# Two binarized depthwise convolutions: transfers by pairs, a ring of bands, the means between conv0's halves

**Profiler page.** One profiled execution on the slowest core, in us unless ns is written; L12 is line 12 of the kernel. 1 busy time (PEld: TensorE's weight loads), 2 busy tenths in 40 slices (PEclk: granted clock), 3 DMA queues, 4 the chain that ended last, 5 costly groups with the idle time before them and its releaser, 6 DMA issues.

```text
span 234.5 us, 5183 instructions; the slowest of 8 cores (229.9 to 234.5 us)
## 1 busy us (share of the span) xinstructions
PE 179.6 (77%) x1666; PEld 165.5 (71%) x1666; DVE 183.8 (78%) x305; ACT 150.7 (64%) x287; POOL 47.8 (20%) x75
## 2 busy tenths in 40 slices
PE   6036768800099998889999999999999899999951
PEld 6035757800088888888888888888888888888840
DVE  6912289900059999999999999999999999999881
ACT  0053798000948888888888888888888888855300
POOL 8920012000111121211111111112222211111000
PEclk9755879975559999999999999999999999999985
DMA  3499999999999889999999999998984444444444
GB/s 80 107 214 248 232 249 165 133 209 213 205 262 259 335 264 327 314 371 263 363 322 299 362 279 374 261 336 260 304 291 154 150 154 150 149 139 144 140 138 137
DMA packets 8377, 54.86 MB, mean 234 GB/s; under 512 B 1322, under 2 KB 1770, under 8 KB 6754
## 3 DMA queue, kind: packets, MB, share of 16 engines
q1 hardware_dynamic: 8206, 54.51, 81.4%
q10 hardware_dynamic: 144, 0.01, 0.0%
HBM read 28.19 MB, written 26.31 MB: 232 GB/s over the span
## 4 chain that ended last, share of the span: by engine, by line
PE 40%; issue 16%; DMA 14%; ACT 13%; DVE 7%; SPq 3%; ACTq 2%; POOL 2%; POOLq 0%; DVEq 0%
PE slots L513 36%; DMA blocks<-x 13%; ACT unread L340 12%; PE slots L489 4%; POOL pair_sums L309 2%; DVE rows L204 2%; SPq L231 2%; DVE blocks L446 2%; DVE sum_rows L404 1%; ACT unread L328 1%; DMA row_taps<-k 1%; SPq L211 1%; DVE signs L437 1%; PE slots L472 1%; DVE row_taps L382 0%
## 5 line engine op out<-in xcount | busy, mean ns | idle before, releaser
L513 PE MATMUL slots<-signs,bands 113*128 113x224 bf16 x1536 | 162.4, 266 | 8.5 <-DVE signs L437 4.2
L513 PEld LDWEIGHTS slots<-signs,bands 113*128 113x128 fp8e4 x1536 | 149.6, 100 | 15.4 <-issue 9.6
L437 DVE SCALAR_TENSOR_TENSOR signs<-slots,means,blocks 112x448 bf16<-112x448 f32 x128 | 78.8, 680 | 3.8 <-DVE means L426 0.8
L340 ACT ACTIVATE unread<-slots 112x896 bf16<-112x896 f32 x64 | 58.0, 912 | 33.5 <-PE slots L513 33.5
L446 DVE TENSOR_TENSOR blocks<-blocks,slots 112x896 f32<-112x896 f32 x64 | 69.5, 1087 | 9.7 <-PE slots L513 6.7
L328 ACT ACTIVATE unread<-blocks 112x896 bf16<-112x896 f32 x64 | 60.1, 946 | 21.0 <-DMA blocks<-x 21.0
L296 POOL TENSOR_SCALAR signs<-compared 112x896 bf16<-112x896 bf16 x30 | 29.1, 968 | 100.3 <-ACT compared L350 100.3
L489 PEld LDWEIGHTS slots<-pair_sums,averager 112*112 112x112 f32 x64 | 9.1, 182 | 36.3 <-issue 36.2
L350 ACT ACTIVATE compared<-blocks,minus_means 112x896 bf16<-112x896 f32 x30 | 31.1, 1035 | 4.2 <-DVE minus_means L428 4.0
L489 PE MATMUL slots<-pair_sums,averager 112*112 112x4 f32 (+1 forms) x64 | 10.7, 238 | 29.7 <-POOL pair_sums L309 28.8
L309 POOL TENSOR_TENSOR pair_sums<-pair_sums,conv_sums 112x2 f32<-112x2 f32 x32 | 6.2, 195 | 74.1 <-ACT unread L340 74.1
(11 more groups left out here) (22 smaller groups left out, 27.1 us busy)
## 6 DMA issues: line engine op xcount, KB each, us to landing
out<-blocks SPq DMA_DIRECT2D x31, 784.0 KB, 9.2
blocks<-x SPq DMA_DIRECT2D x13, 1568.0 KB, 14.5
blocks<-x SPq DMA_DIRECT2D x12, 392.0 KB, 7.5
bands<-band_rows SPq DMA_DIRECT2D x4, 445.4 KB
out<-blocks SPq DMA_DIRECT2D x2, 392.0 KB, 3.1
bands<-band_rows SPq DMA_DIRECT2D x4, 148.7 KB
band_rows<-rows SPq DMA_DIRECT2D x1, 448.4 KB
band_rows<-rows SPq DMA_DIRECT2D x1, 152.2 KB
```

What stands on the lines that cost most here:

```text
L340: nc.scalar.activation(unread[1][:, i % RING, :, :], slot_of(i), ACT.Copy, accum_out=conv_sums[:, p % SUMS, i % PAIR:i % PAIR + 1]).then_i ...
L437: nc.vector.scalar_tensor_tensor(sign_of(1, i, channels), slot_of(i)[:, channels, :], mean1_of(i), item(i)[:, channels, :], ALU.add, ALU.i ...
L513: last = nc.tensor.matmul(slots[:, p % SLOTS, c, 0:PAIR * W], bands[:, at:at + M], signs[layer][:, p % RING, c, :, dx:dx + W], start=(laye ...
```

**Old kernel.**

- median of 3 runs: 233.83 us (233.81 to 234.96)
- the profiled execution: its own time, span of its slowest core: 236.04 us, 234.5 us
- TensorE matmuls, weight loads (they overlap): 179.6 us, 165.5 us
- VectorE: 183.8 us
- ScalarE: 150.7 us
- GpSimd: 47.8 us
- granted TensorE clock from 40 to 58 us, from 80 to 220 us: 0.76, 1.00
- DMA moved: 54.86 MB, mean 234 GB/s

**Computes.**

```python
def _L0_conv_ref(x, kernel):          # _L1_conv_ref is the same
    xq = ste_sign(x)                  # where(x >= 0, 1, -1)
    kq = ste_sign(kernel)
    ...
    return jax.lax.conv_general_dilated(xq, rhs, window_strides=(1, 1), padding='SAME', feature_group_count=C, ...)

def _gn(v, G=32, eps=1e-5):
    g = v.reshape(B_, H_, W_, G, C_ // G)
    m = jnp.mean(g, axis=(1, 2, 4), keepdims=True)
    s = jnp.var(g, axis=(1, 2, 4), keepdims=True)
    return ((g - m) / jnp.sqrt(s + eps)).reshape(v.shape)

x = x + _L0_conv_ref(_gn(x), L0_conv_kernel)
x = x + _L1_conv_ref(_gn(x), L1_conv_kernel)
```

**Modification.**

- Items are loaded and stored by pairs in 15 buffers of a pair; eight pairs are fetched at first (three of them item by item), and each store is followed by the load of the pair eight later, from the first pair on.
- Bands have a ring of two groups; those of the next group are stored and loaded during the pairs of the group before. The first group's loads are split over two queues, and the zeros behind the bands are set by GpSimd.
- TensorE's means come between the two halves of conv0.
- The signs of conv0 for the even item of a pair go from VectorE to GpSimd, in two passes: (x - mean) times 2^120, then clipped to -1 and 0.

```diff
-BLOCK = 4
-BUFFERS = 7
+BAND_RING = 2
+BUFFERS = 15
+FETCHED = 8
+SINGLE_PAIRS = 3
-WARM_UP = (40, 14, 4)
+PLACE_PAIR, STORE_ROWS_PAIR, LOAD_BANDS_PAIR = 0, 1, 3
+WARM_UP = (50, 14, 4)
...
+            load_item(0)
+            store_rows(0)
+            load_item(1)
+            sp.wait_ge(constants_set, CONSTANTS)
+            sp.wait_ge(rows_stored, DMA)
+            load_bands(sp, 0, slice(0, 2))
             sp.wait_ge(sum_rows_ready, 3)
-            load_sums(sp, FIRST_ROWS, BAND_ROWS, OTHERS_AT, other_sums)
-            sp.wait_ge(other_taps_placed, TAPS)
-            sp.dma_start(band_rows[:, FIRST_ROW_W:], rows[:, FIRST_ROW_W:].bitcast(BYTE)).then_inc(other_rows_stored, DMA)
-            for i in range(BEFORE_OTHERS, SINGLE):
-                load_first(i)
-            sp.wait_ge(other_rows_stored, DMA)
-            load_bands(sp, OTHERS_AT, BAND_W, other_bands)
-            for b in range(SINGLE_BLOCKS, BUFFERS):
-                load(b)
+            load_sums(sp, 0)
+            for i in range(PAIR, SINGLE):
+                load_item(i)
+            for p in range(SINGLE_PAIRS, FETCHED):
+                load(p)
             for p in range(PAIRS):
...
                     store(p, slice(0, GROUP))
-                b, q = divmod(p, BLOCK_PAIRS)
-                if q == BLOCK_PAIRS - 1 and b >= 1 and b - 1 + BUFFERS < BLOCKS:
-                    load(b - 1 + BUFFERS)
+                if p + FETCHED < PAIRS:
+                    load(p + FETCHED)
+                g = p // GROUP_PAIRS + 1
+                if g < GROUPS and p % GROUP_PAIRS == STORE_ROWS_PAIR:
+                    store_rows(g)
+                if g < GROUPS and p % GROUP_PAIRS == LOAD_BANDS_PAIR:
...
+                    load_bands(sp, g, slice(0, H // COPIES))
+                    load_sums(sp, g)
...
+            total(0)
+            for p in range(PAIRS - 1):
+                if p + SLOTS < PAIRS:
+                    even, odd = (p + SLOTS) * PAIR, (p + SLOTS) * PAIR + 1
+                    pool.wait_ge(minus_means_ready, p + 1)
...
+                    nc.gpsimd.tensor_scalar(steep[:, :, :], item(even), minus_mean0(even), STEEP,
+                                            ALU.add, ALU.mult).then_inc(steep_ready, 1)
+                    pool.wait_ge(conv0_ready, p + 1)
+                    pool.wait_ge(steep_ready, p + 1)
+                    clip0(even)
+                    pool.wait_ge(compared_ready, p + 1)
+                    clip0(odd)
+                total(p + 1)
...
                 for half in range(HALVES):
                     bit1(p, half)
-                if p + SLOTS < PAIRS:
-                    for i in range((p + SLOTS) * PAIR, (p + SLOTS + 1) * PAIR):
-                        if not by_scalar(i):
-                            sign0(i)
                 for half in range(HALVES):
                     add(p, half)
...
             for p in range(PAIRS):
-                conv(1, p)
+                conv(1, p, 0)
+                conv(1, p, 1)
+                if p + SLOTS < PAIRS:
+                    conv(0, p + SLOTS, 0)
                 if p + 1 < PAIRS:
-                    means(p + 1)
+                    bring_means(p + 1)
                 if p + SLOTS < PAIRS:
-                    conv(0, p + SLOTS)
+                    conv(0, p + SLOTS, 1)
```

More of the change, by code:

```diff
@@ L45 @@
 BAND_ROW = TAPS * PITCH
[L46 to L55, removed]
+GROUP_ROWS = GROUP * LAYERS
+GROUP_BANDS = GROUP_ROWS * BAND_ROW
+REGION = GROUP_BANDS + M - PITCH + 1
+ROW_W = M + REGION
+BAND_RING = 2
 COPIES = 28
-BUFFERS = 7
 PAIR = 2
 PAIRS = ITEMS // PAIR
-BLOCK_PAIRS = BLOCK // PAIR
+GROUP_PAIRS = N // PAIR
+BUFFERS = 15
+FETCHED = 8
+SINGLE_PAIRS = 3
+SINGLE = SINGLE_PAIRS * PAIR
 SLOTS = 2
@@ L77, with twice @@
 HALVED = 1
-CONSTANTS = 7
+CONSTANTS = 9
+FIRST_FILLS = 2
 DMA = 16
+STEEP = 2.0 ** 120
+def twice(half_word):
+    return float(np.array([half_word << 16 | half_word], np.uint32).view(np.float32)[0])
 def sign_conv_kernel(nc, x, k, out):
-    band_rows = nc.dram_tensor("band_rows", [COPIES, ROW_W], BYTE, kind="Internal").ap()
+    band_rows = nc.dram_tensor("band_rows", [COPIES, GROUPS, ROW_W], BYTE, kind="Internal").ap()
     with ExitStack() as ctx:
@@ L90, in sem @@
             return ctx.enter_context(nc.semaphore(name))
-        blocks = sb("blocks", [H, BUFFERS, BLOCK, GROUP, W], F32)
-        bands = sb("bands", [H + 1, BAND_W], FP8)
+        pairs = sb("pairs", [H, BUFFERS, PAIR, GROUP, W], F32)
+        bands = sb("bands", [H + 1, BAND_RING, REGION], FP8)
         signs = [sb(f"signs{layer}", [H + 1, RING, GROUP, PAIR, W + 2], BF16) for layer in range(LAYERS)]
@@ L100, in sign_conv_kernel @@
         compared = sb("compared", [H, GROUP, W], BF16)
+        steep = sb("steep", [H, GROUP, W], BF16)
         averager = sb("averager", [H, H], F32)
         idle = sb("idle", [H, M], BF16)
-        taps = sb("taps", [BAND_ROWS, TAPS, TAPS], F32)
-        row_taps = sb("row_taps", [COPIES, BAND_ROWS, TAPS, TAPS], F32)
+        probe = sb("probe", [H, 1], BF16)
+        row_taps = sb("row_taps", [COPIES, GROUPS, GROUP_ROWS, TAPS, TAPS], F32)
         rows = sb("rows", [COPIES, ROW_W], FP8)
-        zeros = sb("zeros", [1, GAP], FP8)
-        tap_sums = sb("tap_sums", [BAND_ROWS, 3, TAPS], F32)
-        sum_rows = sb("sum_rows", [BAND_ROWS, BAND_ROW + 1], FP8)
+        taps = sb("taps", [GROUPS * GROUP_ROWS, TAPS, TAPS], F32)
+        tap_sums = sb("tap_sums", [GROUPS * GROUP_ROWS, 3, TAPS], F32)
+        sum_rows = sb("sum_rows", [GROUPS * GROUP_ROWS, BAND_ROW + 1], FP8)
         slots = ctx.enter_context(nc.psum_tensor("slots", [M, SLOTS, GROUP, SLOT_PITCH], F32))
-        taps_loaded = sem("taps_loaded")
[L112 to L120, removed]
+        idle_set = sem("idle_set")
+        rows_cleared = sem("rows_cleared")
+        constants_set = sem("constants_set")
+        first_ones_set = sem("first_ones_set")
+        row_taps_loaded = sem("row_taps_loaded")
+        row_taps_signed = sem("row_taps_signed")
+        taps_placed = sem("taps_placed")
+        taps_loaded = sem("taps_loaded")
         taps_signed = sem("taps_signed")
@@ L123, in sign_conv_kernel @@
         sum_rows_ready = sem("sum_rows_ready")
[L124 to L130, removed]
+        rows_stored = sem("rows_stored")
+        bands_loaded = [sem(f"bands_loaded{g}") for g in range(GROUPS)]
         first_loaded = [sem(f"first_loaded{i}") for i in range(SINGLE)]
@@ L149, in pair @@
         def pair(p):
-            b, q = divmod(p, BLOCK_PAIRS)
-            return blocks[:, b % BUFFERS, q * PAIR:(q + 1) * PAIR, :, :]
+            return pairs[:, p % BUFFERS, :, :, :]
         def item(i):
-            return pair(i // PAIR)[:, i % PAIR, :, :]
+            return pairs[:, i // PAIR % BUFFERS, i % PAIR, :, :]
         def channels_of(half):
@@ L172, in mean1_of, with own_mean0, minus_mean0 @@
             return means[:, i // PAIR % SLOTS, i % PAIR:i % PAIR + 1]
[L174 to L178, removed]
+        def own_mean0(i):
+            return slots[0:H, i // PAIR, i % PAIR * BANK_CHANNELS, MEANS0_AT:MEANS0_AT + 1]
+        def minus_mean0(i):
+            return minus_means0[:, i // PAIR % SLOTS, i % PAIR:i % PAIR + 1]
         def image_sums(p):
@@ L185, in image_sum @@
             return image_sums(i // PAIR)[:, i % PAIR:i % PAIR + 1]
[L187 to L191, removed]
         def sign_of(layer, i, channels):
@@ L198, in halved, with place_taps, load_bands, load_sums @@
             return p >= PAIRS - HALVED
-        def place_taps(first, end, at, signal):
-            row = rows[:, M + at:M + at + (end - first) * BAND_ROW].rearrange("r (c d t) -> r c d t", d=TAPS, t=PITCH)
+        def place_taps(g):
+            row = rows[:, M:M + GROUP_BANDS].rearrange("r (c d t) -> r c d t", d=TAPS, t=PITCH)
             for dy in range(TAPS):
[L204 to L218, removed]
+                nc.vector.tensor_scalar(row[:, :, :, TAPS - 1 - dy], row_taps[:, g, :, dy, :],
+                                        -4.0, None, ALU.mult, saturate=False).then_inc(taps_placed, 1)
+        def load_bands(queue, g, parts):
+            for h in range(parts.start * COPIES, parts.stop * COPIES, COPIES):
+                src = bass.AP(band_rows.tensor, g * ROW_W + M + 1 - h, [[GROUPS * ROW_W - 1, COPIES], [1, REGION - 1]])
+                queue.dma_start(bands[h:h + COPIES, g % BAND_RING, 0:REGION - 1].bitcast(BYTE), src
+                                ).then_inc(bands_loaded[g], DMA)
+        def load_sums(queue, g):
+            queue.dma_start(bands[H:H + 1, g % BAND_RING, 0:GROUP_BANDS].bitcast(BYTE).rearrange("p (c t) -> p c t", c=GROUP_ROWS),
+                            sum_rows[g * GROUP_ROWS:(g + 1) * GROUP_ROWS, 0:BAND_ROW].bitcast(BYTE)
+                            ).then_inc(bands_loaded[g], DMA)
         block = ctx.enter_context(nc.Block())
@@ L256, in _, with load_item, load @@
-            sp.wait_ge(other_rows_stored, DMA)
```

(139 more changed lines are left out.)

116 lines of the change are left out of this document (40 added, 76 removed).

**Outcome.** Change in run time: -3.7%.

The changed kernel takes 225.75 us (median of 4 runs, 224.58 to 226.63) against 234.25 us for the kernel before in the same comparison: a ratio of 0.9631, with a 95% interval of 0.9575 to 0.9688. The profiled execution took 224.58 us, with a span of 222.9 us on its slowest core, where that of before had 234.5 us.

The account below looks back on a forecast made before the run. Bounds: ScalarE's load stall at the start and, after the change, the steady loop through the means. 233.8 - 20.3 (stall) + 1.5 (left) + 14 (steps) = 229.0, with conv0 1.5 us earlier 227.5 us; range 219 to 235 us.

Parts of the forecast that it names:

- The stall: ScalarE's 18.29 us wait for a load at the start, with slow steps behind: costs 20.3 us, of which 1.5 us stays.
- The step: Steady step, means between conv0's halves: grows from 5.60 to 5.94 or some 6.05 us; 0.45 us on 31 steps, 14 us.
- The sign off VectorE: Steady step: taking conv0's even-item sign from VectorE doesn't shorten the loop from means to next means.
- The way to a slower end: GpSimd's float32 pass takes twice its bfloat16 pass, conv0 waits for signs: step 6.4 us, kernel 238 us; slower overall 0.18.
- The start: Start of the kernel: conv0 may begin some 1.5 us earlier without the load of zeros.
- The sum: Whole kernel: 233.8 - 20.3 + 1.5 + 14 = 229.0 us, then 227.5 us with the earlier conv0.

**Why the prediction was right in its time and its mechanism.**

**The main cause.** The kernel became faster because the transfers at the start were put in another order and size: the bands of three groups no longer stand ahead of the fourth block, and ScalarE's stall of 18.3 us at 40 us is gone. The transfers, the ring of bands and the earlier start alone, with the means and the signs as before, gave 216.76 us against 235.56 us. What each of these three is worth by itself was not run. The change then gave back more than half of that: with the means between conv0's halves its steady step is 5.95 us in place of 5.60 us, and with the means moved back ahead of conv0, and nothing else, the changed kernel took 212.13 us.

**The stall.** Forecast: the stall and the slow steps behind it cost 20.3 us, of which 1.5 us would stay. The slow steps show in the kernel before: from 50 to 58.6 us TensorE had no work and a granted clock of 0.50, the lower of its two levels (1.2 of 2.4 GHz), and the 48 matmuls of the step behind took 7.44 us in place of 4.80 us. In the changed kernel the first two steps took 6.53 and 6.18 us where a steady one takes 5.95 us, so 0.8 us stayed. That the place of the bands made most of it was shown in the kernel before: with the store of the later bands' rows and the bands put behind two block loads, and nothing else, it fell by 4.8%, to 224.49 us. That order also had the late block issued 8.0 us earlier and with fewer blocks beside it. Against the depth of the fetch alone as the cause stands one run: fetching 14 pairs ahead in the changed kernel, in place of eight, brought no such stall of ScalarE back, but another of TensorE, 17.9 us for bands that were issued too late, and 243.1 us.

**The step.** Forecast: with half of conv0 to cover the road from the means to the signs, the step becomes 5.94 to 6.05 us. It is 5.95 us in the traced step and 5.99 us on average, and the waits are the ones named: 0.69 us for the signs of conv1 and 0.16 us for the addition. Two terms of it were off in opposite ways, which is luck: from the means to the first sign 0.99 us was taken from the old rows, and 0.71 us came (152.10 - 151.39 us), so conv1 starts 2.13 us after the means and not 2.34 us; conv1 and the wait for the addition behind it then took 2.66 us (156.18 - 153.52 us) and not the 2.5 us counted. On 31 steps 14 us were forecast; 0.35 us on each are 10.9 us. The old step is not a bound of the changed kernel, though: with the means ahead of conv0 it would have been 5.52 us, so the price of the means' place is 0.47 us a step and not the 0.35 us that the two traces show.

**The sign off VectorE.** Forecast: it doesn't shorten the loop. Right: with the even item's sign of conv0 put back on VectorE, alone, the changed kernel took 227.34 us, 0.965 of the time before against 0.963. VectorE had 0.39 us to spare ahead of the addition, and 0.68 us of sign cost 0.1 us there. The forecast would have been too simple for the other order: with the means ahead of conv0, the move is worth 4.6 us (216.76 to 212.13 us), and VectorE was busy 95.6% of the steady stretch with the sign and 87.0% without it.

**GpSimd.** The way to a slower end was a float32 pass of GpSimd at twice the time of its bfloat16 one, 1.9 us, and 238 us. It took 1.01 us against 0.95 us, and GpSimd's sum lay ready 1.92 us before the means took it.

**The start.** The term most out of size: 1.5 us was forecast for loads of zeros that go, and the first means copy came 4.0 us earlier (25.47 in place of 29.50 us). The first conv0, in the kernel before and after:

```profile
20.42 4.64 PE L513 MATMUL slots<-signs,bands 113*128 113x224 bf16 x24 [1.89 <-DMA bands<-zeros]
...
16.21 4.64 PE L496 MATMUL slots<-signs,bands 113*128 113x224 bf16 x24 [3.79 <-DMA bands<-sum_rows]
```

It waited for the zeros last, and no longer does. But the rows of the first bands were also stored earlier (issued at 4.69 us in place of 7.78 us) and their loads split over two queues, and no run parts these, so the cause of the 4.0 us stays open.

**The sum.** The forecast of 227.5 us lies nearer to the measured 225.75 us than its terms do. Between the two profiled executions the span fell by 11.6 us, where the sum took off 6.3 us: the steps cost some 3 us less than forecast, the start gave 2.5 us more and the stall nearly 1 us more, and the end behind the last means, which the sum left unchanged, became 1.3 us longer. The medians lie only 8.5 us apart, and which part of the kernel makes that difference no profile shows. That the forecast came within 2 us is in part luck.

**What to carry to other kernels.**

Bytes that are needed late should not stand in a queue ahead of bytes that are needed soon, and a deep fetch is a queue too: it delays the stores, and whatever waits for a buffer or is issued behind that wait. Before moving a small step that everything hangs on (here the means) to where its engine has no wait, count the road from it back to that same engine: if the work left behind it is shorter than the road (1.45 us from the means' start to the end of conv0's second half, against 2.13 us here), the wait only changes its place and grows. A change made of several parts can gain while one of its parts loses; the steady step, read before and after, shows which.

**What the hardware showed.**

Transfers that SyncE issued landed in the order of their issue, as far as these traces were read. In the changed kernel the last load of the first fetch landed at 37.7 us, the first store, issued at 31.56 us, at 39.7 us and the load issued behind it at 42.6 us; with 14 pairs fetched ahead in place of eight, these three came at 56.6, 59.7 and 62.0 us. So that store of 784 KB landed 8.1 us after its issue in the one and 29.6 us after it in the other, with some six more pairs queued ahead of it. The Trainium skill says, on the page "DMA: Bandwidth & Descriptors", section "Queues, rings and completion order", that each DMA engine takes a ring's descriptors in order while completions may overtake each other; the first half agrees with the landings above, and none of them shows the second.

GpSimd's passes did not slow VectorE in the steady step of the changed kernel, although GpSimd's busy time doubled, from 47.8 to 95.9 us. The signs of conv1 took 680 ns and the addition 1087 ns on average before and after, as these rows of the kernel after show (busy us, mean ns):

```profile
L438 DVE TENSOR_TENSOR pairs<-pairs,slots 112x896 f32<-112x896 f32 x64 | 69.6, 1087 | 17.9 <-PE slots L496 15.1
L429 DVE SCALAR_TENSOR_TENSOR signs<-slots,means,pairs 112x448 bf16<-112x448 f32 x128 | 78.8, 680 | 3.6 <-DVE means L421 0.3
```

The Trainium skill, on the page "GPSIMD Engine Reference", section "1. Specifications", says that the two engines share their interfaces to SBUF, and that they contend where VectorE has two inputs from SBUF or runs in a two-port mode. These two operations take one of their large inputs from PSUM, and the trace agrees. A longer pass shows in the start of the kernel before, where VectorE's sign of an even item, its one large input from SBUF, began behind the start of GpSimd's clip and took 1.16 us in place of 0.68 us; one step later the sign began first, at 38.65 us, and took 0.68 us, and the clip took 1.45 us in place of 0.95 us. That this sign runs in a two-port mode the trace doesn't show; it does pass 896 elements in the time in which the sign of conv1 passes 448. The first overlap:

```profile
31.87 0.95 POOL L296 TENSOR_SCALAR signs<-compared 112x896 bf16<-112x896 bf16 x1 [4.47 <-ACT compared L350]
32.15 1.16 DVE L418 TENSOR_SCALAR signs<-blocks,means 112x896 bf16<-112x896 f32 x1
```
